# Reordering the image and token phases of a vision-block kernel, loading expert weights by expert change, and writing the residual straight into the sums

### What is the reference?

```python
x = x + window_attention(_gn(x))      # 8x8 shifted windows, 16 heads of 32, position bias, w_out, b_out
t = to_tokens(x)                      # 16 images x 256 tokens x 128
t = t + attn_block(_ln_t(t))          # top-32 queries of each of 8 heads attend, the rest get mean(V);
                                      # then layer norm, ReLU network 128->512->128, layer norm
t = t + moe(_ln_t(t))                 # 2 shared experts, and 8 routed experts of which each token uses 2

# moe(x):
hs = gelu(einsum('td,nfd->ntf', t, sw1) + sb1[:, None, :])
shared = einsum('ntf,ndf->td', hs, sw2) + sb2.sum(axis=0)
probs = softmax(t @ gate_w.T + gate_b)
top_v, top_i = top_k(probs, 2)
cw = zeros_like(probs).at[arange(T)[:, None], top_i].add(top_v)
hr = gelu(einsum('td,efd->etf', t, rw1) + rb1[:, None, :])
oe = einsum('etf,edf->etd', hr, rw2) + rb2[:, None, :]
return shared + einsum('etd,te->td', oe, cw)
```

### What does the change do?

In the image phase the transposes of the probabilities are split into two halves, with a query/key product between them, and the offset of the layer norm is computed on GpSimd instead of VectorE. In the token phase the product that gathers the top tokens writes another PSUM bank and waits for an earlier event; ScalarE issues a one-element exponential with scale 0 ahead of the last norm; the residual is written straight into the array of sums, and the summed shared bias enters the shared experts' PSUM bank as a product with a row of ones, in place of a GpSimd addition. In the expert phase the first four weight blocks and then at most eight weight changes are loaded by the sync engine's queue, from a table of changes computed on VectorE; TensorE reads from a table how many loads it must have seen; the tiles' rows are loaded from ScalarE's queue. At the end the results come back in four quarters over two queues, ScalarE scales the second pick, VectorE scales and adds the first and then adds the second for four images at once, and four images are stored together.

The diff, cut to its core (the computation of the table of changes on VectorE is left out):

```diff
-BACK = 8
+BACK = 4
...
+        def all_back(eng):
+            for b in range(ROT):
+                eng.wait_ge(S[f"back{b}"], 16 * PER * RUN)
+        def back_of(n):
+            at = n * BACK % (IMGS // 2)
+            return cbuf[n * BACK // (IMGS // 2)][:, at:at + BACK, :]
+        def load_back(eng, n):
+            by_img = d_back.rearrange("(i p k) c -> i p (k c)", i=IMGS, p=P)
+            eng.dma_start(back_of(n), by_img[n * BACK:(n + 1) * BACK].rearrange("i p c -> p i c"))\
+               .then_inc(S[f"xg{n}"], 16)
...
+        def x2_of(im, t=slice(None)):
+            at = slice(t * DIM, (t + 1) * DIM) if isinstance(t, int) else t
+            return acc_all[:, one(im), at].rearrange("p i t -> p (i t)")
         def one(n):
...
-            sp.wait_ge(S["setup"], 29)
-            sp.wait_ge(S["sent"], 16 * PICKS * TILES * IMGS)
-            sp.wait_ge(S["filled"], 16 * IMGS)
+            sp.wait_ge(S["setup"], 30)
             for b in range(ROT):
-                slots_in(0, b, held=False)
-            with sp.Fori(1, RUN) as j:
-                for b in range(ROT):
-                    slots_in(j, b)
-            for b in range(ROT):
-                sp.wait_ge(S[f"back{b}"], 16 * PER * RUN)
-            by_img = d_back.rearrange("(i p k) c -> i p (k c)", i=IMGS, p=P)
+                at = sp.value_load(w_first[0:1, b:b + 1], min_val=P, max_val=NE * P - P)
+                sp.dma_start(wbuf[:, b, :], d_tab[bass.ds(at, P), :]).then_inc(S[f"wg{b}"], 16)
+            sp.wait_ge(S["setup"], 37)
+            with sp.Fori(0, CHANGES) as n:
+                done = sp.value_load(event_of[0:1, 0, one(n)], min_val=1, max_val=NTILE)
+                home = sp.value_load(event_of[0:1, 1, one(n)], min_val=0, max_val=(ROT - 1) * W_ROW)
+                at = sp.value_load(event_of[0:1, 2, one(n)], min_val=0, max_val=NE * P - P)
+                sp.wait_ge(S["yb"], done)
+                sp.wait_ge(S["w_new"], 16 * n + 1)
+                sp.dma_start(wbuf[:, :, :].rearrange("p b f -> p (b f)")[:, bass.ds(home, W_ROW)],
+                             d_tab[bass.ds(at, P), :]).then_inc(S["w_new"], 16)
+            all_back(sp)
+            for n in range(0, IMGS // BACK, 2):
+                load_back(sp, n)
             for n in range(IMGS // BACK):
...
-                sp.dma_start(cbuf[n * BACK // (IMGS // 2)][:, at:at + BACK, :],
-                             by_img[n * BACK:(n + 1) * BACK].rearrange("i p c -> p i c")).then_inc(S[f"c_in{n}"], 16)
-            for im in range(IMGS):
-                sp.wait_ge(S["mixed"], im + 1)
-                sp.dma_start(out[im], acc_all[:, im, :]).then_inc(S["stored"], 16)
-            sp.wait_ge(S["stored"], 16 * IMGS)
+                sp.wait_ge(S["mixed"], n + 1)
+                sp.dma_start(out.rearrange("i p t -> p i t")[:, n * BACK:(n + 1) * BACK, :],
+                             acc_all[:, n * BACK:(n + 1) * BACK, :]).then_inc(S["stored"], 16)
+            sp.wait_ge(S["stored"], 16 * (IMGS // BACK))
...
@@ -536,6 +554,8 @@
             def norm(im):
                 pool.wait_ge(S["ln_ve"], im + 1)
                 power(ln_rstd[:, :], ln_ve[:, :], "ln_rstd")
+                pool.wait_ge(S["ln_rstd"], 2 * im + 1)
+                inc(pool.tensor_tensor(ln_off[:, :], ln_neg[:, :], ln_rstd[:, :], ALU.mult), "ln_rstd")
             def group_norm(im):
...
                 inc(pool.tensor_tensor(both(xfb[:, :]), both(xf[:, :]), row2(R_B2F), ALU.add), "xfb")
-            def acc_init(im):
-                pool.wait_ge(S["x2"], 2 * im + 2)
-                pool.wait_ge(S["init"], 7)
-                inc(pool.tensor_tensor(both(acc_all[:, im, :] if isinstance(im, int) else
-                                            acc_all[:, one(im), :].rearrange("p i t -> p (i t)")), both(x2[:, :]),
...
                 body(it)
-            def weights(i, b, held=True):
-                if held:
-                    pool.wait_ge(S["yb"], i - ROT + 1)
-                    pool.wait_ge(S["acts"], 2 * (i - ROT) + 2)
-                pool.indirect_dma_start(
-                    wbuf[:, b, :], None, d_tab[0:NE * P, :],
...
                         .then_inc(S[f"back{b}"], 16)
-            pool.wait_ge(S["setup"], 29)
-            pool.wait_ge(S["wtab"], 16 * (NE + 1))
-            for i in range(ROT):
-                weights(i, i, held=False)
-            for i in range(ROT, NTILE):
-                give_back(i - ROT, i % ROT)
-                weights(i, i % ROT)
-            for i in range(NTILE - ROT, NTILE):
+            for i in range(NTILE):
                 give_back(i, i % ROT)
...
                 inc(act.activation(half_probs, half_probs, ACT.Exp), "p_exp")
-            def probs_out(im):
-                for j in (0, 1, 3):
+            def probs_out(im, which):
+                for j in which:
...
                     qk_out(im, 1)
                 if mid:
-                    probs_out(im - 1)
+                    probs_out(im - 1, (0, 1))
                 if new:
                     qk_out(im, 2)
+                if mid:
+                    probs_out(im - 1, (3,))
                 if old:
                     norm_apply(im - 2)
...
             def xtop_out(im):
                 act.wait_ge(S["xtop_mm"], im + 1)
-                inc(act.activation(xtop[:, :], B[:, 0:TOK], ACT.Copy), "xtop")
+                inc(act.activation(xtop[:, :], A[:, 0:TOK], ACT.Copy), "xtop")
...
             def last_norm(im):
                 act.wait_ge(S["nc"], NORM_STEPS["nc"] * im + 5)
+                after(act, "tnt_mm", im)
+                after(act, "tn", 3 * im)
+                for t in range(TILES):
+                    inc(act.activation(rown[:, t * DIM:(t + 1) * DIM], x2_of(im, t), ACT.Identity,
+                                       bias=nc_off[:, t:t + 1], scale=n_rs["nc"][:, t:t + 1]), "tn")
+            def rows_out(im):
+                act.wait_ge(S["tn"], 3 * im + 2)
                 after(act, "sent", 16 * PICKS * TILES * im)
-                after(act, "tnt_mm", im)
-                for t in range(TILES):
-                    inc(act.activation(rowb[:, t, 0:DIM], x2[:, t * DIM:(t + 1) * DIM], ACT.Identity,
-                                       bias=nc_off[:, t:t + 1], scale=n_rs["nc"][:, t:t + 1]), "tn")
+                inc(act.activation(rowb[:, :, 0:DIM], rown[:, :].rearrange("p (t c) -> p t c", t=TILES), ACT.Copy), "tn")
             def tnt_out(im):
...
                 if attend:
                     xtop_out(a)
+                if attend:
+                    act.activation(one_exp[:, :], one_exp[:, :], ACT.Exp, scale=0.0)
                 if mix:
...
                     patt_out(a)
                 if mix:
+                    rows_out(x)
                     gelu(x, 0, 0)
...
                 inc(ins, "acts")
+            def slots_in(j, b, held=True):
+                i = j * ROT + b
+                at = act.value_load(row_idx[0:1, one(b * RUN + j)], min_val=0, max_val=SLOTS - SPAN)
+                if held:
+                    act.wait_ge(S["dest"], i - ROT + 1)
+                    act.wait_ge(S["turned"], i - ROT + 1)
+                act.dma_start(xbuf[:, b, :, :], d_rows_of[bass.ds(at, SPAN), :].rearrange("(p s) f -> p s f", s=PER))\
+                   .then_inc(S[f"xg{b}"], 16)
             def tile(i, b, following=True):
                 acts(i, b, 0)
...
             gate_exp()
+            act.wait_ge(S["setup"], 30)
+            act.wait_ge(S["sent"], 16 * PICKS * TILES * IMGS)
+            act.wait_ge(S["filled"], 16 * IMGS)
+            for b in range(ROT):
+                slots_in(0, b, held=False)
             turn_out(0, 0)
             with act.Fori(0, RUN - 1) as j:
                 for b in range(ROT):
                     tile(j * ROT + b, b)
+                    slots_in(j + 1, b)
             for b in range(ROT):
                 tile(NTILE - ROT + b, b, following=b + 1 < ROT)
+            all_back(act)
+            for n in range(1, IMGS // BACK, 2):
+                load_back(act, n)
+            act.wait_ge(S["route"], ROUTE * IMGS + SHARES)
+            for n in range(IMGS // BACK):
+                act.wait_ge(S[f"xg{n}"], 16 * RUN + 16)
+                got = back_of(n).rearrange("p i (t k c) -> p i t k c", t=TILES, k=PICKS)
+                for at in range(BACK):
+                    for t in range(TILES):
+                        mine = got[:, at, t, 1, :]
+                        ins = act.activation(mine, mine, ACT.Copy,
+                                             scale=cw_all[:, n * BACK + at, TILES + t:TILES + t + 1])
+                inc(ins, "scaled")
         @block.tensor
...
                 inc(product((A, B)[t], xv_hi[:, across(t)], xv_lo[:, across(t)], wv_hi[:, :], wv_lo[:, :]), "v_mm")
-            def probs_tr(im):
-                for j in range(HGRP):
+            def probs_tr(im, half):
...
                     qk(im, 1)
                 if mid:
-                    probs_tr(im - 1)
```

(144 more changed lines are left out.)

42 lines of the change are left out of this document (13 added, 29 removed).

### What does the profiler show before the change?

One profiled execution on the slowest core, in us unless ns is written; L12 is line 12 of the kernel. 1 busy time (PEld: TensorE's weight loads), 2 busy tenths in 40 slices (PEclk: granted clock), 3 DMA queues, 4 the chain that ended last, 5 costly groups with the idle time before them and its releaser, 6 DMA issues.

```text
span 959.2 us, 24996 instructions
## 1 busy us (share of the span) xinstructions
PE 743.7 (78%) x8884; PEld 673.0 (70%) x8884; DVE 561.5 (59%) x1837; ACT 433.2 (45%) x925; POOL 447.3 (47%) x465
## 2 busy tenths in 40 slices
PE   0689988889888883678888888888878488989860
PEld 0578777777777772457887787887777388979750
DVE  1677777787787754247767667767665132222217
ACT  1344455544555531125554556554544254555420
POOL 0444556555556530123455533455433276776750
PEclk9898999999999996579999999999989798999985
DMA  9735366554466543211111111111100533232336
GB/s 284 143 55 115 62 134 128 132 143 107 107 138 124 130 82 129 58 39 46 54 56 50 51 54 44 55 55 50 49 13 14 184 103 117 71 96 85 97 108 239
DMA packets 89594, 91.13 MB, mean 95 GB/s; under 512 B 13613, under 2 KB 73777, under 8 KB 89553
## 3 DMA queue, kind: packets, MB, share of 16 engines
q1 hardware_dynamic: 44112, 53.75, 17.9%
q10 hardware_dynamic: 35072, 18.11, 12.3%
q0 software_dynamic: 10368, 18.74, 5.9%
HBM read 71.51 MB, written 47.29 MB: 124 GB/s over the span
## 4 chain that ended last, share of the span: by engine, by line
issue 26%; PE 24%; POOL 18%; DVE 18%; ACT 6%; DMA 6%; POOLq 1%; DVEq 1%; SPq 0%; ACTq 0%
POOL probs_sp L530 4%; POOL back_scratch L661 3%; POOL slot_scratch L611 3%; POOL probs_sp L534 3%; PE psum L914 3%; PE psum L1330 2%; PE psum L915 2%; PE psum L916 2%; DMA wbuf<-expert_scratch,w_cur 2%; PE psum L1143 2%; DVE gsum L1417 2%; ACT L808 2%; DVE acc_all L1920 2%; POOL wbuf L653 2%; PE psum L1132 1%
## 5 line engine op out<-in xcount | busy, mean ns | idle before, releaser
L611 POOL DMA_INDIRECT slot_scratch<-rowb,slot_i x64 | 68.2, 1066 | 167.5 <-DVE slot_i L1757 154.7
L530 POOL TENSOR_TENSOR probs_sp<-probs_sp,gmax 128x1024 f32<-128x1024 f32 x32 | 60.9, 1902 | 115.0 <-DVE gmax L1412 115.0
L661 POOL DMA_INDIRECT back_scratch<-ybuf,dest x80 | 79.2, 991 | 51.1 <-DVE ybuf L1888 27.5
L889 ACT ACTIVATE probs_sp<-psum,wbuf 128x256 f32<-128x256 f32 x160 | 66.7, 471 | 70.7 <-PE psum L916 70.6
L1330 PE MATMUL psum<-wbuf,probs_sp 128*128 128x128 f32 x640 | 79.1, 278 | 0.0
L1330 PEld LDWEIGHTS psum<-wbuf,probs_sp 128*128 128x128 f32 x640 | 76.0, 195 | 0.0
L1869 DVE TENSOR_TENSOR xt_lo<-psum,xt_hi 128x256 fp32r<-128x256 f32 x40 | 17.0, 424 | 98.5 <-ACT xt_hi L884 98.5
L534 POOL TENSOR_TENSOR probs_sp<-probs_sp,grec 128x1024 f32<-128x1024 f32 x32 | 60.9, 1903 | 28.0 <-DVE grec L1419 28.0
L1132 PE MATMUL psum<-ew,probs_sp 128*128 128x128 f32 x512 | 68.6, 280 | 0.1
L1132 PEld LDWEIGHTS psum<-ew,probs_sp 128*128 128x128 f32 x512 | 65.4, 196 | 1.8 <-ACT probs_sp L789 0.5
L914 PE MATMUL psum<-xt_hi,wbuf 128*128 128x256 f32 x160 | 50.7, 317 | 19.5 <-DMA wbuf<-expert_scratch,w_cur 17.3
(11 more groups left out here) (271 smaller groups left out, 2272.0 us busy)
## 6 DMA issues: line engine op xcount, KB each, us to landing
slot_scratch<-pad ACTq DMA_DIRECT2D x16, 1105.0 KB, 9.5
keep_scratch<-pack SPq DMA_DIRECT2D x32, 256.0 KB, 2.6
xall<-keep_scratch SPq DMA_DIRECT2D x64, 128.0 KB, 2.2
expert_scratch<-wbuf SPq DMA_DIRECT2D x11, 512.0 KB, 2.9
xbuf<-slot_scratch SPq DMA_DIRECT2D x40, 130.0 KB, 2.2
xall<-rank_scratch SPq DMA_DIRECT2D x64, 64.0 KB, 1.9
up_raw<-in_up SPq DMA_DIRECT2D x11, 256.0 KB, 3.2
expert_scratch<-in_ew SPq DMA_DIRECT2D x10, 256.0 KB
```

The source lines that it names most:

```text
L530: inc(pool.tensor_tensor(half_probs(hj), half_probs(hj), per_row(gmax, hj), ALU.subtract), "p_sub")
L611: pool.indirect_dma_start(d_rows_of[:, :], bass.IndirectOffsetOnAxis(ap=slot_i[:, k, t:t + 1], axis=0), rowb[:, t, :], None, bounds_check= ...
L661: pool.indirect_dma_start(d_back[:, :], bass.IndirectOffsetOnAxis(ap=dest[:, b, s:s + 1], axis=0), ybuf[:, b, s, :], None, bounds_check=IM ...
L889: ins = act.activation(acts_of[b][:, c, :], psum[:, hh, (c % 2) * SPAN:(c % 2 + 1) * SPAN], ACT.Gelu, bias=wbuf[:, b, W_B1 + c:W_B1 + c + 1])
```

### How fast was the old version?

| | before |
|---|---|
| median of 3 runs | 962.66 us |
| the profiled execution, its own time | 961.09 us |
| its span in the profile | 959.2 us |
| TensorE, matmul busy | 743.7 us (78%) |
| VectorE busy | 561.5 us (59%) |
| GpSimd busy | 447.3 us (47%) |
| ScalarE busy | 433.2 us (45%) |
| stretch 500 to 725 us (token phase): TensorE busy | 189.27 us, granted clock 0.98 |
| stretch 80 to 418 us (mostly image phase): TensorE busy | 275.14 us of 338 us, granted clock 0.91 |
| last weight-consuming matmul's stretch, 930 to 960 us: TensorE busy | 0 us, VectorE 16.89 us |

### What was expected?

Each stage was taken as bound by its own loop; gains of 15 us (images), 28 (tokens), 18 (experts) and 6 (end) sum to 67 us off 962.66, so about 896 us, range 862 to 934.

### Faster or slower?

Run time went down by 6.7%.

The changed kernel took 907.8 us, the median of 4 runs (895.54 to 923.33), against 961.64 us before (4 runs); the ratio of the undisturbed runs is 0.9332, 95% interval 0.9258 to 0.9406. Two of the four executions show a lower TensorE clock (a mean of 0.884 and 0.889 against 0.928 and 0.934) and take 21 to 27 us longer, so that some 40 us of the gain are left in them; such executions, five of 14 of the kernels here that have the changed image phase and none of 36 of those with the old one, are left out of the ratios and of the times given for the experiments.

What follows compares the result with a forecast made beforehand.

Steps and rivals of the forecast that it cites:

- Token phase, predicted 28 us: Token phase: early exponential and other bank shorten each 20.5 us step by 1.7 us, 28 us over 16 steps.
- The table load: Token phase: ScalarE's 1.28 us table load, on the chain each step, comes off it through the early exponential.
- The other term: Token phase: the product gathering the top tokens, 1.13 us behind the attention residual, leaves the chain through the other bank.
- Expert phase, predicted 18 us: Expert phase: loads by expert change return most of the excess from queued weight gathers; 18 us net.
- the give-back: Expert phase: TensorE's register read ahead of each tile and ScalarE's row loads take some gain back, leaving 18 us.
- 30 us of excess: Expert phase: tiles take 4.2 us against 3.43 undisturbed, about 0.75 us each over 40, from weight gathers queued among scatters.
- Image phase, predicted 15 us: Image phase: the query/key product between halves and the moved norm offset shorten 16 steps by somewhat under 1 us each.
- 12.4 us of waiting for the scaled probabilities: Image phase: TensorE's transposes idle 12.4 us in all for scaled probabilities; part of the basis for the 15 us gain.
- End, predicted 6 us: End: fewer scaled adds on VectorE and an earlier first quarter, against four large additions and a larger last store; 6 us.
- The first quarter: End: the first quarter of the results lands earlier; part of the 6 us, with no size of its own.
- the halved scaled additions: End: VectorE's 16.6 us of sums lose half their scaled adds to ScalarE but gain four large additions.
- The way it might have ended slower: Whole kernel: register-read drains, 10 us of unused weight changes and old loop periods give about 985 us; slower chance 0.05.

### Why was the prediction right, and which of its terms were not?

The direction and the size held: 896 us was predicted, 862 to 934 as the range, and 907.8 us was measured (895.54 to 923.33), 6.7% less than before by the ratio. The sum was 67 us; the profiles show 63, the medians 53.8. That the sum came so near the profiles is in part luck: the image phase and the end were put 8.2 and 3.6 us too high, the token and expert phases 1.9 and 5.9 us too low.

**The main cause.** The token phase gave 29.9 us of the 63. Its step fell from 20.52 to 18.59 us, for the larger part because ScalarE's 1.28 us table load left the loop that closes the step: with the early exponential, the one-element activation that brings the load forward, taken out of the changed kernel, and nothing else, the load was back on the chain, the step took 19.93 us (1.34 of the 1.93 us), the token phase 17.2 us longer and the kernel 918.5 us. The second cause is the expert phase, 23.9 us: the tiles of the changed kernel follow each other in TensorE's 3.43 us, without the late weights and without a third indirect DMA a tile on GpSimd.

**Token phase, predicted 28 us, measured 29.9.** The table load was sized rightly: 1.28 us in the row, 1.34 us a step when it is put back. The Trainium skill, "ScalarE: Activation LUTs", section "What ACT_TABLE_LOAD costs", gives 1283 ns for the load, which agrees with the 1.28 us row, and 1380 ns of drain beside it; this case's step shows no second part of that size: in the changed kernel the load starts at 563.14 us, and the activation behind it at 564.43. The other term was mis-sized: the product that gathers the top tokens, 1.13 us, was to come off the chain whole, but putting it back into its old bank lengthened the step by 0.35 us only. In the changed kernel it is still on the chain, as 0.87 us of TensorE's work, and TensorE is busy for 169 of the 180 us from 480 to 660 us: the wait ahead of the product went, the work stayed. What the sum left out made up for it: the GpSimd addition that the change takes away was no term of it, and one such addition put back into the changed kernel lengthened the step by 0.46 us, with GpSimd's scatters on the chain. The three do not stand alone, either. The early exponential and the other bank by themselves, in the kernel before, took the step to 18.98 us for a few images; then TensorE's clock began to fall to half for 3.2 us of every step, the step went back to 20.6 us, and the kernel took 957.4 us, no faster than before. Why the clock holds in the changed kernel is not shown: it held there with the GpSimd addition put back, too.

**Expert phase, predicted 18 us, measured 23.9.** The mechanism was the one forecast, in two parts. A tile's three indirect DMAs take GpSimd 3.94 us, more than TensorE's 3.43: with 36 gathers that move nothing added to the changed kernel, GpSimd's three instructions became the chain at 3.94 us a tile, four tiles took about 15.7 us again, and the stage grew by 16.9 us. And the weights that did change came late, behind the scatters: with only the order of gather and scatters exchanged in the kernel before, the stage lost 10.5 us and the kernel took 947.4 us. The step that was mis-sized is the give-back: of 30 us of excess, the register read ahead of each tile on TensorE and the row loads issued by ScalarE were to leave 18 us, and cost nothing that shows, since the tiles take 3.43 us with them as without. The 36 register reads took 302 ns in the median, beside running products. The Trainium skill, "DMA: Bandwidth & Descriptors", section "Latency and other measured facts", puts the floor of a `tensor_load`, the operation of these reads, at about 600 ns; the 36 here took 296 to 494 ns, and the measurement decides.

**Image phase, predicted 15 us, measured 6.8.** The step that failed is that TensorE's 12.4 us of waiting for the scaled probabilities would come off the time. The wait went (3.3 us are left), but VectorE's wait for the scores rose from 41.5 to 48.9 us, and the step only fell from 20.3 to 19.9 us: the loop through scores, bias, maximum and GpSimd's subtraction still seems to close it. This was read from the two traces and not tried by itself, and the profile gives 42% of the chain from 200 to 242 us to no wait, so what else holds the step stays open.

**End, predicted 6 us, measured 2.4.** Two steps failed. The first quarter was to land sooner, but took 7.89 us, where the first half took 8.35. And the halved scaled additions were to save more: from that landing to the end of the last addition it now took 13.9 us (878.92 to 892.85) in place of 16.8 (940.01 to 956.77), as the four large additions take 1.22 us each, 4.9 of the 8.3 us that half of 16.6 would save. The last store, of four images in place of one, took back 0.9 us (3.35 in place of 2.43).

**The way it might have ended slower** was that the register read would drain TensorE's queue for 1.5 us ahead of each of 36 tiles, unused loads would delay the end by 10 us and the loops would keep their old periods, at about 985 us. It did not come about: no run shows the 1.5 us, and the reads took 0.30 us; no weight load stands on the chain behind the last product, and the loops did shorten. The losses that it names, 54 and 10 us, do not by themselves give 985 us: which gains were set against them was left open. One part of it did show by itself: with two of the edits alone, the token loop ended at its old period, though by the clock and not by another wait on VectorE.

### What carries over to other kernels?

In a loop that several engines close together, look whether a wait ends behind ScalarE's table load: here it cost 1.34 us a step where one did, and a one-element activation of the coming function, issued where ScalarE idles anyway, took it off. Price the edits of such a loop together: here two of them alone moved the step's end to GpSimd's scatters, and a fall of TensorE's clock gave their 1.5 us a step back, so that nothing showed. Count the issue time of work that is skipped, too: 40 gathers, where the changed kernel issues 12 loads, held the pace at 3.94 us a tile where nothing else waited, and delayed those that mattered.

### What was not expected of the hardware?

With two edits alone the same work cost TensorE 18.60 us of busy time a step in place of 16.96. TensorE was idle for 2.0 us of the 4.0 ahead of the fall, and the granted clock then stood at 0.50, its 1.2 GHz level, for 3.2 us of each step, until the end of the phase. Yet the step before the fall had the same two longest pauses, 0.54 and 1.48 us, at 1.00, its 2.4 GHz level. A pause of 1.56 us in a step of the changed kernel with the GpSimd addition put back left the clock at 1.00 as well; so did the three pauses of 0.8 to 1.4 us in each step of the kernel before. What tells these apart stays open here.

An indirect gather whose indices are all out of range, and which moves nothing, took GpSimd 1.04 to 1.05 us, as long as the 40 weight gathers of the kernel before (0.99 to 1.05 us), those that moved a block of weights among them.

A register read on TensorE's queue, 302 ns in the median of 36, went on beside running products: the tiles kept their 3.43 us.
